# A two-layer graph network with routed experts on one core: x loaded a second time in split pieces, routing in uneven batches, and a setup in another order

**Trace summary.** The page is one execution under the profiler, slowest core; times in us unless marked ns, Lnnn a source line. Parts: engine busy times, 40 slices in busy tenths (PEclk is TensorE's granted clock), DMA queues, the critical chain, the costliest instruction groups (busy, mean ns, idle before and its releaser), DMA issues. The chain is left out here.

```text
span 1679.8 us, 22864 instructions
## 1 busy us (share of the span) xinstructions
PE 1302.1 (78%) x6553; PEld 1005.3 (60%) x6554; DVE 812.4 (48%) x2275; ACT 393.3 (23%) x979; POOL 768.5 (46%) x775
## 2 busy tenths in 40 slices
PE   1048999982996399877299999999640799999795
PEld 0046777761885277744288888887530466666442
DVE  3856777730555244434456565652570433333144
ACT  0222333333321033222111222210210122222221
POOL 0547777710055311177277777777185010001482
PEclk7569999996997599978699999999655899999655
DMA  4233333315222433234333333333663321211243
GB/s 130 97 99 98 99 97 101 92 33 140 79 54 82 125 113 112 93 89 120 86 103 104 105 103 103 106 101 103 234 214 97 122 68 57 63 63 58 52 100 92
DMA packets 122577, 167.48 MB, mean 100 GB/s; under 512 B 40987, under 2 KB 93164, under 8 KB 122465
## 3 DMA queue, kind: packets, MB, share of 16 engines
q0 software_dynamic: 52640, 101.02, 21.0%
q1 hardware_dynamic: 68270, 63.50, 12.0%
q10 hardware_dynamic: 1570, 1.78, 0.4%
HBM read 121.30 MB, written 45.34 MB: 99 GB/s over the span
## 5 line engine op out<-in xcount | busy, mean ns | idle before, releaser
L1056 POOL DMA_INDIRECT arena<-xn_dram,shared x270 | 265.5, 983 | 113.8 <-issue 77.1
L590 POOL DMA_INDIRECT arena<-xn_dram,shared x180 | 190.9, 1060 | 60.3 <-issue 53.2
L1957 POOL DMA_DIRECT2D slots_out<-shared x58 | 42.0, 723 | 385.1 <-DVE shared L1936 382.8
L1523 POOL DMA_INDIRECT slots_in<-tok,pos_in x100 | 121.0, 1210 | 177.8 <-DVE pos_in L1660 141.9
L1856 PE MATMUL bank<-arena,work 128*128 x464 | 173.6, 503 | 22.0 <-DVE work L1921 11.9
L1904 ACT ACTIVATE work<-bank,vecs 128x128 f32<-128x128 f32 x352 | 103.4, 366 | 338.0 <-PE bank L1863 338.0
L1870 PE MATMUL bank<-arena,work 128*128 x704 | 172.0, 381 | 0.3 <-ACT work L1904 0.2
L2007 POOL DMA_INDIRECT arena<-slots_out,pos x100 | 121.8, 1218 | 42.1 <-issue 39.6
L1126 PE MATMUL bank<-arena 128*125 128x256 f32 x540 | 131.3, 382 | 3.4 <-DMA arena<-xn_dram,shared 3.3
L1870 PEld LDWEIGHTS bank<-arena,work 128*128 128x128 f32 x704 | 124.7, 190 | 14.6 <-issue 2.4
L1856 PEld LDWEIGHTS bank<-arena,work 128*128 128x128 f32 x464 | 84.6, 195 | 67.7 <-issue 62.4
(11 more groups left out here) (305 smaller groups left out, 2311.4 us busy)
## 6 DMA issues: line engine op xcount, KB each, us to landing
arena<-in_L_ffn_w_dram SPq DMA_DIRECT2D x32, 512.0 KB, 7.9
work<-slots_in SPq DMA_DIRECT2D x116, 128.0 KB
slots_out<-shared POOLq DMA_DIRECT2D x58, 256.0 KB
arena<-xn_dram,shared POOLq DMA_INDIRECT x450, 2.8
arena<-in_L_ffn_w_dram SPq DMA_DIRECT2D x16, 256.0 KB, 4.5
xres<-in_x_dram SPq DMA_DIRECT2D x5, 625.0 KB
xn_dram<-xres SPq DMA_DIRECT2D x5, 625.0 KB
xres<-in_x_dram SPq DMA_DIRECT2D x1, 3125.0 KB
```

The lines of the kernel that those rows point to most:

```text
L590: nc.gpsimd.indirect_dma_start(out=rows16[:, slot, 0:2 * D], out_offset=None, in_=xn16_dram[:, :], in_offset=bass.IndirectOffsetOnAxis(ap= ...
L1056: nc.gpsimd.indirect_dma_start(out=ring[:, slot, :], out_offset=None, in_=xn_dram[:, :], in_offset=bass.IndirectOffsetOnAxis(ap=win_src[:, ...
L1523: nc.gpsimd.indirect_dma_start(out=slots_in[:, :], out_offset=bass.IndirectOffsetOnAxis(ap=pos_in[:, t, k:k + 1], axis=0), in_=tok[:, t, : ...
```

**Timings so far.**

| | us |
|---|---|
| median of three runs | 1678.47 |
| the profiled execution | 1681.46 |
| its span | 1679.8 |
| setup, to the first instruction of the graph stage | 0 to 96.4 |
| dispatch of layer 0, to SP's first load of the expert stage | 381.5 to 568.0 |
| dispatch of layer 1, to the same | 1191.5 to 1296.5 |
| TensorE busy over the span | 1302.1 (78%) |
| VectorE busy | 812.4 (48%) |
| POOL busy | 768.5 (46%) |

**Task.**

```python
x = x + L0_gnn(_layernorm(x), edge_index, W1, b1, gamma, beta, W2, b2)
#   agg = segment_sum(x[src], dst); h1 = (agg + x) @ W1 + b1        (hidden 1024)
#   h1 = relu(batch_norm over all nodes(h1)); out = relu(h1 @ W2 + b2)
x = x + L0_ffn(_layernorm(x), router_w, w1, b1, w2, b2)
#   8 experts of 256 hidden units, two per node by softmax, gelu; out = tokens + sum of weighted outputs
x = x + L1_gnn(_layernorm(x), edge_weight, src, dst, W, b)
#   mean of weighted messages per node, concatenated with x, relu(. @ W.T + b)
x = x + L1_ffn(_layernorm(x), gate_w, gate_b, w1, b1, w2, b2, gamma, beta)
#   16 experts of 512 hidden units, two per node, relu, then a layer norm
```

**Change tried.** It has three parts.

1. *Setup.* Each of the five x loads is cut by rows into 112 and 13 partitions, both counted on the batch's semaphore, whose waits go from 16 to 32. The loads of the shifted dst move from SP's queue, where they stood behind x, to the front of ACT's queue. The matmul that sums `unsorted` writes another bank and is counted by itself, so that `first_i` is cast before the comparison. VectorE's list work (`lists_of`) moves from the end to behind normalise(2), and ACT's copies of `list_ew` to before its casts of batch 3.
2. *Dispatch of layer 0.* The one load of x becomes eight batches of two pieces (112 and 13 rows), with a semaphore for each batch that VectorE waits for at its first tile; the bias b2 is loaded from ACT's queue. The five batches of five tiles become eight: 4, 4, 4, 4, 3, 3, 2, 1. VectorE does two residuals before places(b - 2), where it did three.
3. *Dispatch of layer 1.* The batches are 2, 4, 5, 5, 5, 4.

```diff
@@ setup, SP and ACT
                 for b in range(T // U):
-                    sp.dma_start(xres[:, b * U:(b + 1) * U, :], x_rows[:, b * U:(b + 1) * U, :]).then_inc(s_x[b], 16)
-                sp.wait_ge(s_next, 1)
-                sp.dma_start(dst_b[0:P - 1, :], dst[1:1 + (P - 1) * EC].rearrange("(p c) -> p c", p=P - 1)).then_inc(s_dstb, 16)
-                sp.dma_start(dst_b[P - 1:P, 0:EC - 1], dst[1 + (P - 1) * EC:NE].rearrange("(p c) -> p c", p=1)).then_inc(s_dstb, 16)
+                    for p0, p1 in ((0, 112), (112, P)):
+                        sp.dma_start(xres[p0:p1, b * U:(b + 1) * U, :], x_rows[p0:p1, b * U:(b + 1) * U, :]).then_inc(s_x[b], 16)
 ...
             def _(act):
+                act.wait_ge(s_next, 1)
+                act.dma_start(dst_b[0:P - 1, :], ...).then_inc(s_dstb, 16)
+                act.dma_start(dst_b[P - 1:P, 0:EC - 1], ...).then_inc(s_dstb, 16)
 ...
                     if b:
+                        if b == 4:
+                            for n in range(T // U):
+                                act.wait_ge(s_lt, n + 1)
+                                act.wait_ge(s_lcopy, n + 1)
+                                last = nc.scalar.copy(list_ew[:, n * P:(n + 1) * P], psum[n][:, 2 * P:3 * P])
@@ setup, TensorE and VectorE
+                last.then_inc(s_counts, 1)
                 pe.wait_ge(s_first, 1)
-                last = nc.tensor.matmul(psum[4][0:1, U:U + 1], ones[0:P, 0:1], unsorted, start=True, stop=True)
-                last.then_inc(s_counts, 1)
+                nc.tensor.matmul(psum[5][0:1, 0:1], ones[0:P, 0:1], unsorted, start=True, stop=True).then_inc(s_counts, 1)
 ...
+                dve.wait_ge(s_counts, 2)
+                nc.vector.tensor_copy(first_i, psum[4][0:P, 0:T // U]).then_inc(s_col, 1)
                 dve.wait_ge(s_dstb, 32)
 ...
                 for b in range(1, T // U):
                     statistics(b)
                     normalise(b - 1)
+                    if b == 3:
+                        for n in range(T // U):
+                            lists_of(n)
@@ dispatch
-            B = T // U
+            EDGE = (0, 4, 8, 12, 16, 19, 22, 24, T) if first else (0, 2, 6, 11, 16, 21, T)
+            B = len(EDGE) - 1
+            batch_of = [next(b for b in range(B) if t < EDGE[b + 1]) for t in range(T)]
+            def span(b):
+                return range(EDGE[b], EDGE[b + 1])
 ...
-                        sp.dma_start(b2g_bc, L0_gnn_b2.partition_broadcast(128)).then_inc(s_w2, 16)
-                        sp.dma_start(xres[:, :, :], x.rearrange("(t p) d -> p t d", p=P)).then_inc(s_xl, 16)
+                        x_rows = x.rearrange("(t p) d -> p t d", p=P)
+                        for b in range(B):
+                            for p0, p1 in ((0, 112), (112, P)):
+                                sp.dma_start(xres[p0:p1, EDGE[b]:EDGE[b + 1], :], x_rows[p0:p1, EDGE[b]:EDGE[b + 1], :]).then_inc(s_xl[b], 16)
 ...
                     def residual(t):
                         if first:
+                            if t in EDGE:
+                                dve.wait_ge(s_xl[batch_of[t]], 32)
                             dve.wait_ge(s_y, t + 1)
 ...
-                        dve.wait_ge(s_xl, 16)
                     link(nc.vector.memset(cum[:, 0, :], 0.0))
 ...
                             if b < B:
-                                for t in range(b * U, b * U + 3):
+                                for t in span(b)[0:2]:
                                     residual(t)
                             if b >= 2:
                                 places(b - 2)
```

More of the change, by code:

```diff
@@ L490, in normalise, with lists_of @@
                                                 ALU.subtract, ALU.mult).then_inc(s_n, 1)
[L492 to L500, removed]
+                def lists_of(b):
                     dve.wait_ge(s_lt, b + 1)
@@ L506, in _ @@
                     nc.vector.tensor_scalar(col_list[:, b * P:(b + 1) * P], codes[:, b, :], 2000.0, -2000.0, ALU.min, ALU.max)
+                statistics(0)
+                for b in range(1, T // U):
+                    statistics(b)
+                    normalise(b - 1)
+                    if b == 3:
+                        for n in range(T // U):
+                            lists_of(n)
+                normalise(T // U - 1)
+                dve.wait_ge(s_tr, 1)
+                nc.vector.tensor_copy(vecs[:, :], psum[7][:, 0:VROWS])
+                nc.vector.tensor_copy(gateT[0][:, :, :], psum[6][:, 0:DC * E0].rearrange("p (c e) -> p c e", c=DC))
         def first_graph_dense():
@@ L1434, in dispatch @@
             s_w2 = sem("s_w2"); s_wl = sem("s_wl"); s_bn = sem("s_bn"); s_bns = sem("s_bns"); s_norm = sem("s_norm")
-            s_y = sem("s_y"); s_ycopy = sem("s_ycopy"); s_x = sem("s_x"); s_st = sem("s_st"); s_var = sem("s_var")
+            s_y = sem("s_y"); s_ycopy = sem("s_ycopy"); s_x = sem("s_x"); s_xl = [sem(f"s_xl{b}") for b in range(B)] if first else []; s_st = sem("s_st"); s_var = sem("s_var")
             s_sq = sem("s_sq"); s_rs = sem("s_rs"); s_tok = sem("s_tok"); s_lt = sem("s_lt"); s_lc = sem("s_lc")
@@ L1457, in _ @@
                     if first:
-                        sp.wait_ge(s_xl, 16)
+                        for b in range(B):
+                            sp.wait_ge(s_xl[b], 32)
                         sp.wait_ge(s_zero, 1)
@@ L1550, in transposes_and_logits @@
                     def transposes_and_logits(b):
-                        for t in range(b * U, (b + 1) * U):
+                        for t in span(b):
                             pe.wait_ge(s_tok, t + 1)
@@ L1577, in _ @@
                             if b < B:
[L1578 to L1579 removed]
+                                for t in span(b)[0:2]:
+                                    product(t)
                             if b >= 2:
@@ L1582, in _ @@
                             if b < B:
-                                for t in range(b * U + 2, (b + 1) * U):
+                                for t in span(b)[2:]:
                                     product(t)
@@ L1682, in _ @@
                             if b < B:
-                                for t in range(b * U + 3, (b + 1) * U):
+                                for t in span(b)[2:]:
                                     residual(t)
```

92 lines of the change are left out of this document (44 added, 48 removed).

**Outcome.** Faster: a run takes 3.1% less time than it did.

The changed kernel takes 1625.8 us (median of four runs, 1623.79 to 1627.62) against 1678.25 before (four runs, 1678.01 to 1679.61) on the same chip: ratio 0.9686, 95% interval 0.9669 to 0.9702. The forecast was 1628.0. The profiled execution took 1625.81 (span 1623.9), 55.65 less than the profiled one of before, which lay 3 us above its median. In all that follows a stage lasts from SP's first issue in it to SP's first issue in the next.

| stage | before | after | difference | forecast |
|---|---|---|---|---|
| setup (to SP's first load of the graph stage) | 97.15 | 83.33 | -13.8 | -15.5 |
| graph part, layer 0 (same code) | 284.4 | 280.7 | -3.7 | 0 |
| dispatch, layer 0 | 186.5 | 152.9 | -33.5 | -32.5 |
| experts and combine, layer 0 (same code) | 252.6 | 251.3 | -1.3 | 0 |
| graph part, layer 1 (same code) | 370.8 | 369.0 | -1.8 | 0 |

A forecast was written before the change was run, and what follows sets the result against it. Bounds: setup by the transfer queue of 125-row loads, dispatch 0 by the x wait, TensorE, then POOL, dispatch 1 by POOL. Savings 15.5 + 32.5 + 2.7 = 50.7 us: profiled 1681.46 to 1630.8, less 3.0 for the median: 1628, range 1612 to 1646.

The forecast's parts named there:

- x spreads over 16 engines: Setup: 112-row pieces use 16 engines where 125 rows used about five; x and the record write come 17 us earlier.
- rival A: x loads: the split pieces move no faster than 125 rows did; setup gains 0 to 2 us, 1643 us; chance 0.12.
- the 23 to 24 GB/s: Setup: rate taken for each engine carrying x, making the 385 to 425 KB less worth 16 to 18.5 us.
- The 1.5 us to be lost behind the list work: Setup: list work moved forward holds back batches 3 and 4, delaying the fourth xn16 write; 1.5 of 17 us lost.
- The wait for x: Dispatch of layer 0: TensorE's 22.70 us of idle time behind the single x load go.
- loop of 114.6: Dispatch of layer 0: TensorE's first to last product takes 114.6 us, before 130.1, including three lower-clock spells of 1.95.
- The tail: Dispatch of layer 0: last product to last pos_in cast takes 11.4 us in place of 19.8, through smaller last batches.
- POOL decided: Dispatch of layer 0: POOL's scatters end last, at 530.0, 2 us after VectorE's sums; stage -32.5 us.
- a gap of 3.56 after four scatters: Dispatch of layer 1: POOL starts earlier, then pauses some 3 us after its fourth scatter; stage -2.7 us.
- Rival B: Setup gains 9 us more because pauses before the record write shrink, POOL gathers at 28 to 32; 1618 us; chance 0.12.
- Rival C: Dispatches: small batches, through TensorE restarts and VectorE's fixed costs, give back 12 to 15 us; 1641 us; chance 0.15.
- Rival D: Dispatch of layer 0: frequent transposes keep TensorE's clock low, 80 us more, 1707 us, slower than before; chance 0.03.

The follow-up runs named there:

- run 2: Setup in its old order with only the x loads cut into 112 and 13 rows, dispatches as in the changed kernel: 1624.83 us, ratio 0.9675.
- run 1: Changed kernel with x in whole pieces of 125 rows in the setup and the dispatch of layer 0: 1643.05 us, ratio 0.9775.
- run 10: Changed kernel with the setup's fp16 writes also cut into 112 and 13 rows and the record write ahead of the pads: 1617.48 us, ratio 0.9607.
- run 4: Changed kernel with one 125-row load of x and one wait in the dispatch of layer 0, uneven batches kept: 1648.8 us, ratio 0.9815.
- run 5: The changed kernel again, nothing altered: 1628.34 us, ratio 0.9675.
- run 3: Changed kernel with five even batches of five tiles in the dispatch of layer 0, x still in split pieces: 1640.11 us, ratio 0.9765.
- run 6: Changed kernel with five even batches of five tiles in the dispatch of layer 1: 1630.6 us, ratio 0.9705.
- run 11: run 10 with the dst, src and edge weight loads and the record write split, list work back at the setup's end: 1617.49 us, ratio 0.9606.
- run 7: Changed kernel with xres rows unpadded from the dispatch of layer 0 on: 1628.59 us, ratio 0.9691.
- run 12: The kernel of run 11 again, in five rounds: 1609.31 us, ratio 0.9578.

**Why the prediction was right.**

*The setup.* The step that x spreads over 16 engines held, and that POOL's gather moves with it: run 2 shows that this one edit is the gain, run 1 that the others aren't. By the rule of the Trainium skill ("DMA: Bandwidth & Descriptors", section "Why a DMA increments its semaphore by 16 and not by 1"), the largest divisor up to 16, 125 rows go over 5 engines and 112 over 16; shares of 0.34 and 1.10 agree. The Trainium skill's "Rules for kernel authors" on the same page would have made rival A; the 15 us of run 2 decide against it here, as the whole of 125 rows did not use all engines. Mis-sized was the rate: I gave each of 16 engines the 23 to 24 GB/s that one of five had. They have 235 / 16 = 14.7. By that rate x takes 13.6 us (3.2 MB at 235 GB/s) where my terms had 8.5 to 10, so 4 to 5 us more, an estimate; the gather came 3 us late, at 41.24 for 38: 13.9 us in place of 17. The record write was not issued at 19.8, as soon as its data exist, but at 25.88: SP was still issuing x until 21.8 and then the pads. Run 10, which issues it before the pads, shows that its place counts. The 1.5 us to be lost behind the list work were not lost: the fourth batch's low halves were late (67.6), but the writes (a share of 0.34 from 54 to 78, without a gap) were later. The two errors cancel in part, which is luck: -13.8 for -15.5.

*The dispatch of layer 0.* The wait for x counted in full (run 4: 22.76). The forecast's loop of 114.6 was 111.4, because one spell at a lower clock came (455.98: 8.84 us for two products that take 7.15 elsewhere; the granted clock was 0.64 from 455.5 to 460), not three, some 4 us less. In run 5, the same kernel, none came, so their number is in part chance, which my sum took for a fixed cost. The tail held (the last pos_in is cast at 495.73, 10.9 after the last product, forecast 11.4), and POOL decided, as said. TensorE began 9.4 us into the stage, before 6.7, and its last wait there was for ACT's batch norm; that gave 2.6 back, so that -33.5 for -32.5 is two misses of about 3 us against each other. In run 3 it began 9.1 us in, in run 4, with one load of x, 7.2: it looks as if the many loads on the queue delay the small b2 and W2 (the trace puts the wait down to b2 in the kernel before and in runs 3, 4 and 5), but no run isolates it.

*Layer 1.* First scatter 13.8 us into the stage (before 20.3), a gap of 3.56 after four scatters (forecast some 3): -2.4 for -2.7, and run 6 gives the 2.4 back.

*The rest.* Rival B needed the records at 28 to 32; they stayed 15 us behind their issue. Rival C needed 12 to 15 us of restarts beyond the sum; the loop is only 5.2 us longer than with five batches (run 3), and shorter than the sum. Rival D: one spell in the whole loop. Of the 6.1 us by which the profiled pair differs beyond the three stages, none is shown to belong to the change: the same code ranged over 4.5 us and 5 us in the two graph stages (run 11 aside), and the profiled execution of before lay 3 us above its median. The three stages give 49.7 us for the 50.7 forecast; the medians differ by 52.5.

**What to carry to other kernels.**

When a DMA-bound stretch shows a share of the engines near a third, look at its row count before its order: in the setup, cutting 125 rows into 112 and 13 gave 15 us, all the reordering around it nothing, and without the cut a loss. In the dispatch the same cut bought nothing, as a wait for each batch was enough. Then find the next transfer of the same shape on the path (here the fp16 writes, 5.7 us; then the records ahead of the pads, 5.0, and run 11's three edits together, 8 to 9 of the stage). In a pipeline whose last stage is one engine's fixed list of operations, the size of the last batches sets how many of them are left when the producer is done; make them small at the end, and small at the start where that engine is the bound from the first.

**What was not expected of the hardware.**

- One engine of five moved 23 GB/s of x, one of sixteen 14.7, while the weights, in pieces of 1 KB as well, came at 345 / 16 = 21.6 over the same sixteen.
- POOL pauses for 3.4 to 4.2 us before the 40th scatter of a dispatch in all 28 dispatches of the 14 traces (546.55 and 495.04 are two), whether the batches are five, six or eight. No run explains it.
- One indirect DMA took 5.51 us where its neighbours take 0.95, without a cause in the trace; run 7 has one of 5.04 as its stage's first, and none of the 450 gathers of any other trace is above 1.62.
- A VectorE tensor_scalar that takes 0.21 to 0.31 us elsewhere took 4.14 beside POOL's tensor_tensor (53.52), and 3.38 in run 10. Being beside it is not enough: in run 11, with the list work at the end, POOL's run from 54.63 to 57.7 and those of VectorE at 55.03 to 56.91 take 0.28 to 0.35. In runs 11 and 12 none took over 0.70.
